# A five-layer graph network over one 4096 x 4096 matrix: loads of the GCN layer in pairs of squares, and twelve turned squares written to DRAM by a later stage

## The chip, the core and the metric

One core of a Trainium2 chip. The metric is device time in microseconds (us). The engines are TensorE (PE in the profile; PEld its weight loads), VectorE (DVE), ScalarE (ACT), GpSimd (POOL) and SyncE (SP), which here only issues DMAs. All DMAs of the core share 16 DMA engines.

## The reference, cut to what matters

`x` is 4096 x 64, `adj` 4096 x 4096 (64 MB, float32), used by every layer:

```python
for k in range(2):                                  # layer 0, two hops
    x = tanh(concat([adj @ x, x], 1) @ W[k])
deg = adj.sum(0) + 1; z = rsqrt(deg)[:, None] * (x @ W) # layer 1, GCN: adj.T
out = relu(rsqrt(deg)[:, None] * (adj.T @ z + z) + b)
terms = [x, L @ x]                                  # layer 2, Chebyshev, L = adj
for _ in range(2, 4): terms.append(2 * (L @ terms[-1]) - terms[-2])
```

Each layer is followed by a residual sum (but the hops between) and a layer norm. Layer 3 is graph attention, which the kernel does by gathering one neighbour for each row.

## The kernel before, in words

`adj` is cut into 8 x 8 **squares** of 512 x 512 (1 MB each); (i, k) is row panel i, column panel k. `adj @ v` needs a square turned (transposed), `adj.T @ v` needs it as it lies. The stages, by the names of the code:

- **HOP1**: all 64 squares are loaded as they lie, in halves of a pair (two neighbouring squares, 256 rows each, so that a DMA run is 4 KB), turned by TensorE (16 transposes a square, line 749), evacuated by ScalarE into one of four tiles (line 1110), multiplied, and most of them written turned to the DRAM tensor `turned_scratch` by ScalarE's DMA queue (`save`, line 1092): 52 squares. Squares below the diagonal do both hops' work in one multiplication (line 776).
- **HOP2**: the squares on and above the diagonal; 24 come back turned from DRAM, 12 (`is_again`) are loaded as they lie, turned again and then written.
- **PULL**, `adj.T @ z` for the squares on and above the diagonal (`pull_row`, line 821), row by row between the rows of HOP2, as soon as that row's `z` is ready. Squares that were turned again in HOP2 are still in their slots; the other 24 are loaded, one square at a time (2 KB runs, line 656).
- **COLUMN**, `adj.T @ z` for the 28 squares below the diagonal (`pull_column`, line 833), column 6 first, column 0 last, 2 KB runs. As columns are finished, `pulled_rows(k)` and VectorE's `norm_pulled(k)` make the rows `y2` of panel k.
- **BELOW**, the part of `adj @ y2` below the diagonal (`multiply_below`, line 801). For k of 1 and more the squares come turned from DRAM (21). The seven squares of column 0 are still there from COLUMN, and `swap` turns them in place: 16 transposes into four banks (line 938), four copies back by ScalarE (line 1202).
- **CHEB1, CHEB2, CHEB3**: 36 turned squares each, from DRAM (line 653); squares off the diagonal do two products in one multiplication in CHEB1 and CHEB2.

Loads go into an arena of 14 **slots** of 1 MB: ten for the ring, and four that HOP1 and HOP2 use for turned tiles and that are free for loads from COLUMN on. `places` (module level) walks the fixed list of loads in order of first use and gives each load the slot whose last use comes first. SyncE issues the loads in that order, and before each one `await_slot` waits until the slot's last user has been multiplied (or pulled, or turned). So one load that waits for its slot holds all that come behind it.

Of the kernel before, what the change touches and what calls it, by code (L numbers as in the profile page):

```python
# [12 lines left out]
P = 128  # L13
# [27 lines left out]

HOP1, HOP2, PULL, COLUMN, BELOW, CHEB1, CHEB2, CHEB3 = range(8)
# [4 lines left out]
S_H1, S_H2, S_GCN, S_ONE, S_C3 = range(5)  # L47
# [25 lines left out]

def is_early(i, k):

    return i > 3 or (k - i) % 2 == 0
# [12 lines left out]
def is_kept(stage, i, k):  # L89
    return k < i or is_early(i, k) if stage == HOP1 else not is_early(i, k)  # L90
# [57 lines left out]
def sequence():  # L148
# [8 lines left out]
    seq += column_pulls(6) + column_pulls(5) + column_pulls(4) + pulls(ROW_ORDER[HOP2][-1])  # L157
    seq += column_pulls(3) + column_pulls(2) + column_pulls(1) + belows(6) + belows(5) + belows(4)
    seq += column_pulls(0) + belows(3) + belows(2) + belows(1) + belows(0)
# [13 lines left out]
def last_scan(load):  # L173

    if len(load) == 4:
        return max(SCAN_NO[HOP1, load[1], k] for k in (2 * load[2], 2 * load[2] + 1))
    return SCAN_NO.get(load)


def is_paired(stage, i, k):  # L180

    return stage == HOP1 and (i > 0 or k > 1)


def loads_of(item):
# [3 lines left out]
    if is_paired(*item):  # L189
        return [(HOP1, i, c // 2, half) for half in range(2)]  # L190
# [4 lines left out]
    return [item]  # L195

# [116 lines left out]
def bank_order():  # L313
# [13 lines left out]
    rows += [("pulled", k) for k in range(PANELS - 1, -1, -1)]  # L327
# [35 lines left out]
def build(nc, x, adj, w_hop, w_gcn, b_gcn, w_cheb, w_gat, att_self, att_neigh, b_gat, out):  # L363
    ctx = ExitStack()
    with ctx:
# [9 lines left out]
        turned_dram = nc.dram_tensor("turned_scratch", [PANELS, PANELS, P, TILE], F32, kind="Internal")  # L375
        feats_dram = nc.dram_tensor("feats_scratch", [N, F], F32, kind="Internal")
# [18 lines left out]
        stack = sb("stack", [P, 5, F])  # L395
# [64 lines left out]
        swapped_back = sem("swapped_back")  # L460
        summed = sem("summed")
# [83 lines left out]
        def lying(square, m):  # L545

            if not is_paired(*square):
                return slot_of(SLOT[square])[:, m, :]
            _, i, k = square
            start = SLOT[HOP1, i, k // 2, m // 2] * TILE + (2 * (m % 2) + k % 2) * PANEL  # L550
            return arena[:, start:start + PANEL]

        def tile_of(square):

            return slot_of(RING + tile_slot(square) if square in TURN_NO else SLOT[square])

# [58 lines left out]
        def _(sp):  # L615
            def await_slot(square):
# [13 lines left out]
                else:  # L630
                    sp.wait_ge(multiplied, MULT_NO[user] + 1)
                if last_scan(gone) is not None:
                    sp.wait_ge(scanned, last_scan(gone) + 1)

            def load(square):
                await_slot(square)
                if len(square) == 4:
                    _, i, c, half = square
# [6 lines left out]
                if stage in (HOP1, PULL) or square in TURN_NO:  # L645
                    source = adj[i * PANEL:(i + 1) * PANEL, k * PANEL:(k + 1) * PANEL]
                elif stage == COLUMN:
                    source = adj[k * PANEL:(k + 1) * PANEL, i * PANEL:(i + 1) * PANEL]
# [79 lines left out]
        def _(pe):  # L728
# [24 lines left out]
            def await_tile(square, b):  # L753
                if square not in TURN_NO:
                    have(square)
# [3 lines left out]
            def multiply(square, slot):  # L759
# [11 lines left out]
                for b in range(PB):  # L771
                    if b % 2 == 0:
                        await_tile(square, b + 1)
                    tile = tile_of(square)[:, b, :]
# [8 lines left out]
            def multiply_below(item):  # L783
# [10 lines left out]
                for b in range(PB):  # L794
                    for r in held:
                        square = (BELOW, k, r) if k else (COLUMN, k, r)
                        have(square)
                        if k == 0 and b == 0:
                            pe.wait_ge(swapped_back, PB * r)
                        lone = len(held) == 1  # L800
                        ins = pe.matmul(bank[side(b if lone else r), :], vectors[:, k * PB + b, 0, :],  # L801
                                        slot_of(SLOT[square])[:, b, :], start=(b <= lone), stop=(b >= PB - 1 - lone))
                ins.then_inc(multiplied, 1)

            def pull_row(i):

                pe.wait_ge(z_ready, ROW_ORDER[HOP2].index(i) + 1)
                for item in pulls(i):
# [7 lines left out]
                    held = loads_of(item)  # L816
# [926 lines left out]
```

## Time and profile before

| | |
|---|---|
| median of 3 runs | 1043.7 us (1041.61 to 1045.08) |
| the profiled execution | 1043.66 us, span 1041.8 us |
| TensorE | busy 927.4 us (89%), mean granted clock 0.964 |
| DMA | 375.64 MB, mean 361 GB/s |
| VectorE, ScalarE, GpSimd | busy 47%, 25%, 7% |

The times are the median over runs and one profiled execution whose span is the profile's time axis: it starts at the first instruction. The stages follow each other on that axis: HOP1 up to 317 us, HOP2, PULL and COLUMN up to some 586 us, the rest of BELOW up to 642.5 us, CHEB1 and CHEB2 up to 892 us, CHEB3 to 972 us, then the gather and the last norm. A TensorE that is called busy is not one at its peak: multiplications are pipelined and their ends are modelled.

### The profile page before, as it was taken

What the parts mean: (1) busy time and instruction counts of PE and PEld (TensorE: products, weight loads), DVE (VectorE), ACT (ScalarE), POOL (GpSimd) and SP (SyncE); (2) the same over time, 40 slices, a digit from 0 to 9 for tenths busy, and PEclk for the clock granted to TensorE, in tenths of its full rate; (3) what the DMA queues carried; (4) which work ended last, traced back from release to release, by engine and by line L of the source; (5) the groups of instructions that cost most, each with busy time, mean ns of one, the idle gap of its engine ahead of it and who ended that gap; (6) DMA issues with size and microseconds to landing.
All of it is one profiled execution on the core that took longest, in us unless ns stands there. A gap on an engine that the chain in (4) does not pass through costs nothing.

```text
span 1041.8 us, 11917 instructions
## 1 busy us (share of the span) xinstructions
PE 927.4 (89%) x4290; PEld 457.8 (44%) x4290; DVE 485.1 (47%) x1313; ACT 261.8 (25%) x709; POOL 74.6 (7%) x88
## 2 busy tenths in 40 slices
PE   5999999998999999898788899999999999999600
PEld 4565665665665434333223353444444444334300
DVE  6786856666531535435256433342124211455545
ACT  3676655554544412211000130000000000000000
POOL 4000000000000000000000010111102200000173
PEclk9999999999999999999999999999999999999855
DMA  9999999999999999999999999999989998995012
GB/s 308 398 417 419 420 421 420 422 422 420 423 420 403 375 393 400 408 412 391 387 387 406 409 418 421 421 388 348 349 294 361 368 353 318 372 422 211 17 37 44
DMA packets 99599, 375.64 MB, mean 361 GB/s; under 512 B 19344, under 2 KB 19408, under 8 KB 71760
## 3 DMA queue, kind: packets, MB, share of 16 engines
q1 hardware_dynamic: 86352, 297.81, 73.7%
q10 hardware_dynamic: 9216, 67.11, 15.3%
q0 software_dynamic: 3968, 9.90, 2.9%
q8 instruction: 36, 0.59, 0.2%
q14 instruction: 27, 0.22, 0.1%
HBM read 305.59 MB, written 69.21 MB: 360 GB/s over the span
## 4 chain that ended last, share of the span: by engine, by line
PE 77%; DMA 13%; POOL 3%; DVE 3%; issue 3%; ACT 0%; SPq 0%; POOLq 0%; DVEq 0%; ACTq 0%
PE pe_far L776 28%; PE pe_near L779 18%; DMA arena<-in_adj_dram 13%; PE pe_turn L749 10%; PE pe_rows L857 4%; POOL vectors L722 3%; PE pe_more L749 3%; PE pe_far L779 2%; PE pe_far L821 2%; PE pe_more L821 2%; PE pe_turn L801 2%; PE pe_near L801 2%; PE pe_flip L850 1%; PE pe_rows L1026 1%; PE pe_turn L938 1%
## 5 line engine op out<-in xcount | busy, mean ns | idle before, releaser
L776 PE MATMUL pe_far<-arena,vectors 128*128 128x512 f32 x672 | 296.9, 595 | 0.6 <-DVE vectors L1580 0.5
L779 PE MATMUL pe_near<-arena,vectors 128*64 128x512 f32 x880 | 212.3, 608 | 7.6 <-ACT half_sums L1135 5.0
L776 PEld LDWEIGHTS pe_far<-arena,vectors 128*128 128x128 f32 x672 | 124.9, 191 | 143.3 <-issue 142.3
L1313 DVE MAX8 top<-arena 128x8 f32<-128x512 f32 x256 | 158.3, 681 | 61.7 <-DMA arena<-in_adj_dram 58.4
L1110 ACT ACTIVATE arena<-pe_turn 128x512 f32<-128x512 f32 x240 | 137.1, 595 | 138.2 <-PE pe_turn L749 137.0
L749 PE MATMUL pe_turn<-ident,arena 128*128 128x128 f32 x960 | 124.6, 281 | 16.9 <-issue 9.6
L749 PEld LDWEIGHTS pe_turn<-ident,arena 128*128 128x128 f32 x960 | 109.3, 144 | 59.0 <-issue 47.6
L779 PEld LDWEIGHTS pe_near<-arena,vectors 128*64 128x64 f32 x880 | 56.1, 137 | 111.2 <-issue 84.0
L712 POOL DMA_INDIRECT pulled_sums<-in_adj_dram,cut_no_u x32 | 30.5, 952 | 793.0 <-DVE vectors L1305 586.6
L1567 DVE TENSOR_TENSOR sums<-pe_far,sums 64x512 f32<-64x512 f32 x14 | 9.6, 683 | 150.4 <-PE pe_far L776 150.4
L833 PE MATMUL pe_turn<-arena,vectors 128*64 128x512 f32 x224 | 54.0, 603 | 14.0 <-DMA arena<-in_adj_dram 13.9
L749 PE MATMUL pe_more<-ident,arena 128*128 128x128 f32 x256 | 40.2, 281 | 0.0
L821 PE MATMUL pe_more<-arena,vectors 128*64 128x512 f32 x152 | 38.6, 595 | 1.3 <-DMA arena<-in_adj_dram 1.3
L1110 ACT ACTIVATE arena<-pe_more 128x512 f32<-128x512 f32 x64 | 38.7, 605 | 0.4 <-PE pe_more L749 0.3
L1110 ACT ACTIVATION_READ_ACCUMULATOR arena<-pe_turn 128x1 f32 x192 | 38.7, 202 | 0.1
L821 PE MATMUL pe_far<-arena,vectors 128*64 128x512 f32 x136 | 34.1, 596 | 4.5 <-DMA arena<-in_adj_dram 2.9
L1385 DVE TENSOR_TENSOR sums<-sums,half_sums 64x512 f32<-64x512 f32 x16 | 11.0, 686 | 56.8 <-ACT sums L1137 56.6
L833 PEld LDWEIGHTS pe_turn<-arena,vectors 128*64 128x64 f32 x224 | 14.4, 136 | 49.6 <-DMA arena<-in_adj_dram 29.6
L857 PEld LDWEIGHTS pe_rows<-stack,sums 128*128 128x128 f32 x192 | 23.8, 194 | 22.8 <-issue 22.8
L722 POOL DMA_INDIRECT vectors<-feats_scratch,neighbour_u x32 | 32.7, 1021 | 9.9 <-issue 9.4
L749 PEld LDWEIGHTS pe_more<-ident,arena 128*128 128x128 f32 x256 | 31.5, 146 | 0.0
L857 PE MATMUL pe_rows<-stack,sums 128*128 128x64 f32 x192 | 26.8, 283 | 4.2 <-issue 2.4
(180 smaller groups left out, 679.5 us busy)
## 6 DMA issues: line engine op xcount, KB each, us to landing
arena<-turned_scratch SPq DMA_DIRECT2D x153, 1024.0 KB, 10.2
arena<-in_adj_dram SPq DMA_DIRECT2D x128, 1024.0 KB, 18.3
turned_scratch<-arena ACTq DMA_DIRECT2D x64, 1024.0 KB, 8.4
vectors<-in_x_dram SPq DMA_DIRECT2D x8, 128.0 KB, 14.1
feats_scratch<-below SPq DMA_DIRECT2D x8, 128.0 KB, 3.0
out_dram<-shared SPq DMA_DIRECT2D x4, 256.0 KB, 2.6
pulled_sums<-in_adj_dram,cut_no_u POOLq DMA_INDIRECT x32, 7.9
vectors<-feats_scratch,neighbour_u POOLq DMA_INDIRECT x32, 2.4
```

The costliest lines, as they stand in the source:

```text
L712: pool.indirect_dma_start(cuts[:, b % CUTS, :], None, adj_cuts, bass.IndirectOffsetOnAxis(cut_no_u[:, b:b + 1], 0))\
L722: pool.indirect_dma_start(attended[:, b, :], None, feats_dram[:, :], bass.IndirectOffsetOnAxis(neighbour_u[:, b:b + 1], 0))\
L749: ins = pe.transpose(turn_bank(use)[:, m * P:(m + 1) * P], lying(square, m)[:, b * P:(b + 1) * P], ident[:, :])
L776: ins = pe.matmul(bank[:, :], vectors[:, k * PB + b, slot:slot + 2, :].rearrange("p a f -> p (a f)"), tile, start=(first and b == 0), stop ...
L779: ins = pe.matmul(bank[side(b), :], vectors[:, k * PB + b, slot, :], tile, start=(first and b < 2), stop=(last and b >= 2))
L801: ins = pe.matmul(bank[side(b if lone else r), :], vectors[:, k * PB + b, 0, :], slot_of(SLOT[square])[:, b, :], start=(b <= lone), stop=( ...
L821: ins = pe.matmul(bank[side(m if lone else square[2]), :], z[:, i * PB + m, :], slot_of(SLOT[square])[:, m, :], start=(m <= lone), stop=(m ...
L833: ins = pe.matmul(bank_of(square)[side(m), :], z[:, r * PB + m, :], slot_of(SLOT[square])[:, m, :], start=(r == k + 1 and m < 2), stop=(r ...
L857: ins = pe.matmul(pe_rows[:, b, 0:width], source[:, b * P:(b + 1) * P], w, start=(e == 0), stop=(e == len(terms) - 1))
L1110: act.activation(tile_of(square)[:, b, :], turn_bank(use)[:, :], ACT.Copy, accum_out=total if square[0] == HOP1 else None).then_inc(evacua ...
L1313: ins = dve.max(top8[:, m, :], lying(square, m))
L1385: ins = dve.tensor_tensor(to, to, half_of(stage, i)[half, :], ALU.add)
```

## The change

Three things, by the code. (1) HOP2's squares that are turned again are now whole pairs (`AGAIN`: rows 0 and 1 columns 4 to 7, rows 2 and 3 columns 6 and 7, again 12), and they, PULL and COLUMN are all loaded as halves of a pair, in 4 KB runs. Odd rows of PULL take the square left of the diagonal with them, so COLUMN has 24 squares, pulled in 12 pairs, column pair 2 first and pair 0 last. (2) The 12 squares of rows 2 to 7 in columns 0 and 1 (`is_swapped`) are no longer written by HOP1. COLUMN's loads of them stay in their 12 slots, `swap` turns all twelve in place between the products of BELOW, and ScalarE's queue then writes them to a new tensor, `swapped_scratch`, from which CHEB2 loads them. (3) A slot that held such a square is free only when its write is done.

Counted by the lists of both kernels: loads of `adj` 128 before and after (1 MB each); loads of turned squares 153 before, 136 and 12 of `swapped_scratch` after; writes 64 before, 52 and 12 after, HOP1's share 52 before and 40 after. Swaps 7 before, 12 after.

```diff
+AGAIN = {0: (2, 3), 1: (2, 3), 2: (3,), 3: (3,)}
 def is_early(i, k):
-    return i > 3 or (k - i) % 2 == 0
+    return k // 2 not in AGAIN.get(i, ())
...
 def is_kept(stage, i, k):
-    return k < i or is_early(i, k) if stage == HOP1 else not is_early(i, k)
+    if stage == HOP1:
+        return k < i and not is_swapped(k, i) or k >= i and is_early(i, k)
+    return not is_early(i, k)
+
+def is_swapped(k, r):
+    return k < 2 and r > 1
...
-def column_pulls(k):
-    return [(COLUMN, k, r) for r in range(k + 1, PANELS)]
+def column_pulls(c):
+    return [(COLUMN, c, r) for r in range(PANELS - 1, 2 * c + 1, -1)]
...
+SWAPS = [(k, r) for c in range(1, QUARTERS) for k in (1, 0) for r in (2 * c, 2 * c + 1)]
+Y2_ORDER = (6, 5, 4, 3, 2, 1, 0, 7)
...
     if stage == PULL:
-        return [(HOP2 if is_again(i, k) else PULL, i, k) for k in pair(i, c)]
+        return halves(PULL, i, c)
+    if stage == COLUMN:
+        return halves(COLUMN, c, i)
+    if stage == CHEB2 and c < i and is_swapped(c, i):
+        return halves(CHEB2, i, c // 2)
     if stage == BELOW:
-        return [(BELOW, i, r) if i else (COLUMN, i, r) for r in pair(i + 1, c)]
+        return [load for r in pair(i + 1, c)
+                for load in (halves(COLUMN, r, i // 2) if is_swapped(i, r) else [(BELOW, i, r)])]
...
+                if gone[0] == COLUMN and gone[2] == 0:
+                    sp.wait_ge(swapped_stored[gone[1]], 32)
...
-            pull_column(6)
-            pull_column(5)
-            pull_column(4)
+            pull_column(column_pulls(2))
+            pull_column(column_pulls(1)[:-1])
             pull_row(ROW_ORDER[HOP2][-1])
...
+            pull_column(column_pulls(0)[5:])
             below_rows(6)
             below_rows(5)
             pulled_rows(2)
             below_rows(4)
+            swap(0)
             pulled_rows(1)
+            below_rows(3, ((1,), (2,)))
             pulled_rows(0)
-            below_rows(2, (4, 5, 6))
-            below_rows(1, (7,))
-            below_rows(0)
+            below_rows(2, ((3,), (4,), (5,)))
+            pulled_rows(7)
+            below_rows(1, ((6, 7), (8, 9), (10,)))
+            below_rows(0, ((11,),))
...
+            for n, (k, r) in enumerate(SWAPS):
+                act.wait_ge(swapped, PB * (n + 1))
                 for b in range(PB):
+                    act.activation(lying((COLUMN, r, k), b), swap_bank(b)[:, :], ACT.Copy).then_inc(swapped_back, 1)
+                if k == 0 and r % 2 == 1:
+                    act.wait_ge(swapped_back, PB * (n + 1))
+                    for row in (r - 1, r):
+                        for half in range(2):
+                            at = SLOT[COLUMN, row, 0, half] * TILE
+                            act.dma_start(swapped_dram[row, half], arena[:, at:at + TILE]).then_inc(swapped_stored[row], 16)
```

SyncE's loads of BELOW before, the first 13 of the 21 (the seven loads of `in_adj_dram` between them are column 0 of COLUMN); `multiplied` is raised by a product of BELOW or a Chebyshev stage, `pulled` by one of PULL or COLUMN:

```order
L653 DMA arena<-turned_scratch 128x2048 [waits stored3,pulled] x2
L653 DMA arena<-turned_scratch 128x2048 [waits stored1,pulled]
L653 DMA arena<-turned_scratch 128x2048 [waits stored3,pulled]
L653 DMA arena<-turned_scratch 128x2048 [waits stored2,pulled]
L653 DMA arena<-turned_scratch 128x2048 [waits stored0,pulled]
L656 DMA arena<-in_adj_dram 128x4x512 [waits pulled] x7
L653 DMA arena<-turned_scratch 128x2048 [waits stored3,pulled]
L653 DMA arena<-turned_scratch 128x2048 [waits stored1,multiplied] x2
L653 DMA arena<-turned_scratch 128x2048 [waits stored3,multiplied] x2
L653 DMA arena<-turned_scratch 128x2048 [waits stored2,multiplied]
```

And in the changed kernel, the last loads of COLUMN (line 680) and behind them the first 12 of the 16 of BELOW (line 691):

```order
L680 DMA arena<-in_adj_dram 128x2x1024 [waits pulled] x20
L691 DMA arena<-turned_scratch 128x2048 [waits stored3,pulled] x2
L691 DMA arena<-turned_scratch 128x2048 [waits stored1,multiplied]
L691 DMA arena<-turned_scratch 128x2048 [waits stored3,multiplied]
L691 DMA arena<-turned_scratch 128x2048 [waits stored2,multiplied]
L691 DMA arena<-turned_scratch 128x2048 [waits stored0,multiplied]
L691 DMA arena<-turned_scratch 128x2048 [waits stored3,multiplied]
L691 DMA arena<-turned_scratch 128x2048 [waits stored1,multiplied] x2
L691 DMA arena<-turned_scratch 128x2048 [waits stored3,multiplied] x2
L691 DMA arena<-turned_scratch 128x2048 [waits stored2,multiplied]
```

Before, the first seven loads of BELOW wait for a pull, so they can be issued ahead of any product of BELOW, and the 21 loads use seven slots; after, two wait for a pull and the other fourteen for a product of BELOW. By `places` in the changed kernel, the twelve slots of COLUMN pair 0 are in use until the products of BELOW with k of 1 and 0, so all 16 loads of BELOW share the two slots that are left, 10 and 11.

TensorE's order there, before, from the last pull of COLUMN on (line 833 a pull, 857 a projection, 801 a product of BELOW, 938 a swap, whose other two rows are left out after the first one):

```order
L833 MATMUL pe_turn<-arena,vectors 64x512 x28
L857 MATMUL pe_rows<-stack,pulled_sums 128x64 x4
L938 MATMUL pe_far<-ident,arena 128x128 x4
L938 MATMUL pe_more<-ident,arena 128x128 x4
L938 MATMUL pe_turn<-ident,arena 128x128 x8
L801 MATMUL pe_near<-arena,vectors 64x512 x8
...
L801 MATMUL pe_turn<-arena,vectors 64x512 x8
```

and after, with the lines of the changed kernel (877 a pull, 901 a projection, 842 a product of BELOW, 981 a swap):

```order
L877 MATMUL pe_turn<-arena,vectors 64x512 x8
L842 MATMUL pe_near<-arena,vectors 64x512 x4
L842 MATMUL pe_turn<-arena,vectors 64x512 x8
L901 MATMUL pe_rows<-wb,pulled_sums 128x64 x4
L842 MATMUL pe_far<-arena,vectors 64x512 x4
L842 MATMUL pe_more<-arena,vectors 64x512 x8
L981 MATMUL pe_far<-ident,arena 128x128 x4
L981 MATMUL pe_more<-ident,arena 128x128 x4
L981 MATMUL pe_turn<-ident,arena 128x128 x8
L901 MATMUL pe_rows<-wb,pulled_sums 128x64 x4
L842 MATMUL pe_near<-arena,vectors 64x512 x8
```

Column 0 of COLUMN, which stood behind the products of BELOW with k from 6 to 4, now stands ahead of all products of BELOW, and twelve swaps in place of seven stand between them.

## Rows read from the trace of the kernel before

**Rows 1.** Windows, one stage each: busy time by engine (instructions), granted clock, DMA share, GB/s.

```profile
0.00:317.00 317.00, 300.08 (x1630) 185.38 (x1632) 201.69 (x488) 178.52 (x552) 11.04 (x23) 0.98 1.02 409
317.00:368.00 51.00, 49.14 (x284) 24.30 (x282) 17.47 (x75) 19.71 (x38) 0.00 (x0) 1.00 1.00 389
368.00:586.00 218.00, 191.63 (x902) 73.75 (x900) 99.61 (x290) 26.41 (x49) 0.00 (x0) 1.00 1.04 398
586.00:642.50 56.50, 55.71 (x314) 27.01 (x310) 20.91 (x55) 15.05 (x29) 3.08 (x3) 1.00 1.01 420
642.50:892.00 249.50, 246.18 (x748) 110.43 (x750) 68.42 (x144) 14.54 (x25) 27.39 (x29) 1.00 0.94 356
```

**Rows 2.** Windows: 4 KB loads with writes in HOP1, then 2 KB loads alone.

```profile
60.00:160.00 100.00, 100.00 (x599) 61.75 (x598) 70.26 (x171) 64.87 (x202) 0.00 (x0) 1.00 1.02 419
480.00:537.00 57.00, 47.19 (x210) 17.02 (x207) 23.32 (x71) 2.78 (x5) 0.00 (x0) 1.00 1.05 387
```

**Rows 3.** Timeline of PE, first instruction after a gap: start, length, idle before.

```profile
177.38 1.50 PE L749 MATMUL pe_turn<-ident,arena 128*128 128x128 f32 x12 [1.62 <-issue]
248.52 1.55 PE L749 MATMUL pe_turn<-ident,arena 128*128 128x128 f32 x12 [2.90 <-issue]
...
574.80 1.94 PE L833 MATMUL pe_turn<-arena,vectors 128*64 128x512 f32 x8 [1.69 <-DMA arena<-in_adj_dram]
```

**Rows 4.** Windows around two gaps, of 2.90 us at 245.6 and of 1.69 us at 573.1.

```profile
246.00:248.00 2.00, 0.00 (x0) 0.00 (x0) 0.00 (x0) 0.00 (x0) 0.00 (x0) 1.00 1.01 422
...
250.00:252.00 2.00, 2.00 (x7) 1.40 (x6) 1.93 (x5) 1.69 (x6) 0.00 (x0) 0.50 1.03 418
252.00:254.00 2.00, 2.00 (x4) 0.72 (x3) 1.91 (x4) 0.00 (x0) 0.00 (x0) 0.69 1.06 420
...
575.00:577.00 2.00, 1.74 (x8) 0.29 (x4) 1.81 (x4) 0.00 (x0) 0.00 (x0) 1.00 1.05 386
```

**Rows 5.** Timeline of SP: issue of PULL's load (0, 0) and of its neighbour.

```profile
367.75 1.08 SPq L656 DMA_DIRECT2D arena<-in_adj_dram  x2
```

**Rows 6.** Chain of waits, from the end of COLUMN on: start, length, what.

```profile
585.60 1.94 PE pe_turn L833 x8
587.54 1.04 PE pe_rows L857 x8
...
594.23 0.59 PE pe_far L938 x4
594.82 0.44 PE pe_more L938 x4
595.25 0.87 PE pe_turn L938 x8
...
629.67 1.72 PE pe_near L801 x8
631.39 3.43 PE pe_turn L801 x16
...
641.74 0.70 DVE below L1492
```

**Rows 7.** DMA issues in the stretch 770 to 772 us: count, KB, us to landing.

```profile
arena<-turned_scratch SPq DMA_DIRECT2D x1, 1024.0 KB, 4.8
```

**Rows 8.** Timeline of ACT in one swap, copies back.

```profile
596.16 0.60 ACT L1202 ACTIVATE arena<-pe_far 128x512 f32<-128x512 f32 x1 [3.73 <-PE pe_turn L938]
596.66 0.59 ACT L1202 ACTIVATE arena<-pe_more 128x512 f32<-128x512 f32 x1
597.13 1.09 ACT L1202 ACTIVATE arena<-pe_turn 128x512 f32<-128x512 f32 x2
```

**Rows 9.** Timeline of VectorE, first and last step of one `norm_pulled`, panel 7.

```profile
515.82 0.42 DVE L1476 TENSOR_TENSOR spare<-pe_rows,dinv 128x256 f32<-128x256 f32 x1 [0.47 <-PE pe_rows L857]
...
521.41 0.43 DVE L1305 TENSOR_TENSOR vectors<-spare,root_y 128x256 f32<-128x256 f32 x1
```

**Rows 10.** Timeline of PE, first product of CHEB1.

```profile
642.48 1.94 PE L779 MATMUL pe_near<-arena,vectors 128*64 128x512 f32 x8 [0.79 <-DVE below L1492]
```

More of the change, by code:

```diff
@@ L44 @@
 W_H1A, W_H1X, W_H2A, W_H2X, W_GCN, W_C0, W_C1, W_C2, W_C3, W_GAT = range(10)
-S_H1, S_H2, S_GCN, S_ONE, S_C3 = range(5)
+S_H1, S_H2, S_ONE, S_C3 = range(4)
 S_EVEN, S_ODD, S_C2 = range(3)
@@ L173, in last_scan @@
 def last_scan(load):
-    if len(load) == 4:
+    if len(load) == 4 and load[0] == HOP1:
         return max(SCAN_NO[HOP1, load[1], k] for k in (2 * load[2], 2 * load[2] + 1))
@@ L180, in is_paired @@
 def is_paired(stage, i, k):
-    return stage == HOP1 and (i > 0 or k > 1)
+    return stage == HOP1 and (i > 0 or k > 1) or stage == HOP2 and is_again(i, k)
+SWAPS = [(k, r) for c in range(1, QUARTERS) for k in (1, 0) for r in (2 * c, 2 * c + 1)]
+Y2_ORDER = (6, 5, 4, 3, 2, 1, 0, 7)
 def loads_of(item):
@@ L326, in bank_order @@
     rows.append(("hop2", ROW_ORDER[HOP2][-1]))
-    rows += [("pulled", k) for k in range(PANELS - 1, -1, -1)]
+    rows += [("pulled", k) for k in Y2_ORDER]
     for i in ROW_ORDER[CHEB1]:
@@ L460, in build @@
         swapped_back = sem("swapped_back")
+        swapped_stored = [sem(f"swapped_stored{r}") for r in range(PANELS)]
         summed = sem("summed")
@@ L545, in lying @@
         def lying(square, m):
-            if not is_paired(*square):
+            stage, i, k = square
+            if (stage, i, k) in SLOT:
                 return slot_of(SLOT[square])[:, m, :]
-            _, i, k = square
-            start = SLOT[HOP1, i, k // 2, m // 2] * TILE + (2 * (m % 2) + k % 2) * PANEL
+            start = SLOT[PULL if stage == HOP2 else stage, i, k // 2, m // 2] * TILE + (2 * (m % 2) + k % 2) * PANEL
             return arena[:, start:start + PANEL]
@@ L637, in load @@
                 if len(square) == 4:
-                    _, i, c, half = square
+                    stage, i, c, half = square
+                    if stage == CHEB2:
+                        sp.wait_ge(swapped_stored[i], 32)
+                        sp.dma_start(arena[:, SLOT[square] * TILE:(SLOT[square] + 1) * TILE], swapped_dram[i, half])\
+                            .then_inc(loaded[SLOT[square]], 16)
+                        return
                     rows, two = i * PANEL + half * (PANEL // 2), 2 * PANEL
@@ L644, in load @@
                 stage, i, k = square
-                if stage in (HOP1, PULL) or square in TURN_NO:
+                if stage == HOP1:
                     source = adj[i * PANEL:(i + 1) * PANEL, k * PANEL:(k + 1) * PANEL]
-                elif stage == COLUMN:
-                    source = adj[k * PANEL:(k + 1) * PANEL, i * PANEL:(i + 1) * PANEL]
                 else:
@@ L754, in await_tile @@
                 if square not in TURN_NO:
-                    have(square)
+                    for load in loads_of(square):
+                        have(load)
                 else:
@@ L1423, in raise_diagonal @@
             def raise_diagonal(i):
-                square = PULL, i, i
-                dve.wait_ge(loaded[SLOT[square]], 16 * LOADS[square])
-                start = SLOT[square] * TILE
-                own = arena[:, start:start + PB * (PANEL + P)].rearrange("p (m n) -> p m n", m=PB)[:, :, 0:P]
-                dve.tensor_tensor(own, own, ident[:, :].unsqueeze(1).to_broadcast([P, PB, P]), ALU.add)\
-                    .then_inc(diagonal_raised, 1)
+                for half, load in enumerate(halves(PULL, i, i // 2)):
+                    dve.wait_ge(loaded[SLOT[load]], 16 * LOADS[load])
+                    start, step = SLOT[load] * TILE + i % 2 * PANEL + 2 * half * P, 2 * PANEL + P
+                    own = arena[:, start:start + 2 * step].rearrange("p (m n) -> p m n", m=2)[:, :, 0:P]
+                    ins = dve.tensor_tensor(own, own, ident[:, :].unsqueeze(1).to_broadcast([P, 2, P]), ALU.add)
+                ins.then_inc(diagonal_raised, 1)
             def add_pulled(i):
```

160 lines of the change are left out of this document (76 added, 84 removed).

## The prediction

> **What bounds the kernel now.** I read the windows by stage first. Up to 642.5 us the DMA share never falls under 1.00, but TensorE is busy 300 of 317 us in HOP1, 49 of 51 us after it, 192 of 218 us from 368 to 586 us, and 55.7 of 56.5 us from there to CHEB1 [rows 1]. So HOP1 and the last part of BELOW are TensorE's, with DMA full beside it; the 218 us of PULL and COLUMN are DMA's. From 642.5 us on TensorE is busy 246 of 249.5 us and DMA has slack (0.94). What a load costs I read from its rate: a square is 1.049 MB, so 2.50 us at the 419 GB/s of HOP1's 4 KB loads and writes, and 2.71 us at the 387 GB/s of 2 KB loads alone [rows 2]; the turned squares run at 420, in the stage from 586 us on [rows 1]. That is what one costs in a full queue. One that has the DMA engines to itself takes 4.8 us from issue to landing [rows 7], so its first 2.3 us can't be had from bandwidth. And I read which gaps lower TensorE's clock: after 2.90 us of idling the granted clock was 0.50 in one stretch of 2 us and 0.69 in the next, that is 1.2 GHz for some 3.3 us, while after gaps of 1.62 and 1.69 us it stayed at 2.4 GHz [rows 3, 4].
>
> **HOP1, the writes that leave it.** Twelve writes fewer are 30 us of DMA at 2.50 us, in a stage that TensorE bounds. They return TensorE's gaps there, 1.62 and 2.90 us [rows 3], and about 1.6 us that the low clock behind the second took. I take 6 us; if those gaps are no late loads, 0. The freed bandwidth can't be stored up, since the ten slots of the ring limit how far loads run ahead.
>
> **PULL and COLUMN, up to the last load of COLUMN.** Before, PULL's load (0, 0) is issued at 367.75 us [rows 5] and the last load of COLUMN has landed when its pull starts at 585.60 us [rows 6]: 217.8 us for 75 loads and 5 writes. By the rates, 54 loads of 2 KB runs at 2.71, 21 turned squares and 5 writes at 2.50 and 2.3 us for the last landing give 213.6 us; 4 us are left over as stalls. After, the same place comes 6 us earlier, at 362 us, and from it to the last load of COLUMN there are 70 loads and 4 writes (six squares of BELOW no longer stand before it). The 4 KB runs appear before only mixed with writes, so their rate alone isn't shown; the nearest rows are 419 and, as the other bound, 387. I take 419, since the writes mixed in move at a like rate: 74 x 2.50 + 2.3 = 187 us. TensorE has about 171 us of products, pulls, turns and projections in that time, 91% of it where it had 85% of 218, so I double the stalls to 9 us (bounds 4 and 15). COLUMN's last load lands at 362 + 187 + 9 = 558 us. At 387 for its 54 loads of `adj` it would be 569 us.
>
> At this place a rule speaks against the first part of the change. The Trainium skill, "DMA: Bandwidth & Descriptors", Specifications, asks only for 512 B a transfer for line rate; by that 2 KB and 4 KB runs are alike and the 569 us hold. The trace, with 387 and 419, does not bear it out.
>
> **BELOW, through two slots.** This is where I expect the loss. With twelve slots held, 16 loads of BELOW go through slots 10 and 11, two of them ahead, fourteen each behind a product of BELOW. That product is 1.72 us for a single square and 3.43 us for a pair [rows 6], 1.9 and 3.6 us with its start. A load waited for alone lands after 4.8 us, the second of two issued together after 4.8 + 2.5 = 7.3 us. By the order of the list there are eight rounds, each from a product's end to the next product's end that frees a slot: (5,7), then a pair: 4.8 + 3.6 = 8.4; (4,5), single: 6.7; (4,7), pair: 8.4; (3,4) and (3,5): 7.3 + 3.6 = 10.9; (3,6) and (3,7): 10.9; (2,3), single: 6.7; (2,5): 8.4; (2,6) and (2,7): 10.9. The sum is 71.3 us. Swaps 0 to 4, 1.9 us each [rows 6], and three projections lie in those waits and cost nothing; without the waits they would cost 13 us. VectorE's `norm_pulled`, 6 us from first to last step [rows 9], has two rounds or more for each panel that is asked for, so `y2` is not late.
>
> TensorE idles in these waits. Where no swap stands in a wait, or one of 1.9 us in a wait of 4.8 to 7.3 us, more than 2.8 us of idling remain: five or six times. Each then costs some 2 us at 1.2 GHz [rows 4]: 11 us (bounds 0, and 24 if the clock stays at 1.2 GHz all through, which doubles the rounds' 24 us of products).
>
> After swap 3 ScalarE's queue writes 4 MB. They share the engines with the loads of the last two rounds; 10 us of writes beside 7.5 us of loads I count at 5 us (bounds 0 and 10).
>
> **The tail, up to CHEB1.** Behind the last round stand swaps 5 to 11 (13.3 us), six pairs (20.6), one single (1.7) and a projection (1.0). Two swaps back to back, or a product that needs the swap just done, wait for ScalarE's copies, 2.3 us a swap [rows 8]: four such places, 1.2 us where only a bank is awaited and up to 2.6 where all are, 6 us. VectorE's last addition takes 0.7 us [rows 6], and the first product of CHEB1 shows a gap of 0.79 us behind it [rows 10]. Together 43.4 us (bounds 40 and 50).
>
> **The sum.** The last pull of COLUMN ends 3.6 us after 558, the first product of BELOW 1.9 us later: 563.5. Rounds 71.3, clock 11, writes 5, tail 43.4: CHEB1 starts at 694 us, where before it starts at 642.5 us [rows 10]: 52 us later. Behind that I count nothing. CHEB1 starts with a cold queue, but its first seven products take 21 us on TensorE before the fourth panel row, loads come every 2.5 us, a product off the diagonal takes 3.4 us; the last 4 MB of writes fit into that, and TensorE bounds CHEB1 and CHEB2 as before. The five loads saved over the whole kernel lie in BELOW, whose loads no longer wait for bandwidth but for a round trip. The profiled execution took 1043.66 us, as much as the median of 1043.7: **1096 us**.
>
> **Rivals.** *Two slots are enough (faster).* If a load were there whenever TensorE has done the swap and projection between two products, BELOW would be TensorE's time alone: from 553 us (4 us of stalls) 3.4 for the pull, 28 squares at 1.72, 12 swaps at 1.9, four projections and 0.8, CHEB1 at 632 us, 10 us early: 1033 us. It decides where TensorE's work between a freed slot and the next product is longer than 4.8 us for one load or 7.3 us for two; a swap and a projection are 2.9. For it speaks that DMA is otherwise idle then; against it, the eight waits on `multiplied` in SyncE's order and the 4.8 us. The Trainium skill's "Trainium Kernel Development and Optimization", Best Practices, recommends double buffering to overlap DMA with compute, which two slots are; 4.8 us against 2.9 us [rows 6, 7] speak against it here.
>
> *Half of the loss.* Stalls of 4 us, no clock loss, no clash with the writes, a tail of 40: 553 + 5.5 + 71.3 + 40 = 670, 27 us late, 1071 us.
>
> *The clock stays down through the rounds.* 24 in place of 11 us: 1109 us. For it: TensorE is busy less than half of each round. Against it: swaps and projections break the gaps.
>
> *The longer runs bring nothing.* 2.71 us a load after all: 11 us more, 1107 us. That the first part of the change does not do what it says is this case. With both: 1120 us.
>
> **Chances.** The forecast with its own bounds, 1077 to 1107: 0.60. Clock down: 0.14. No gain from longer runs: 0.06. Half of the loss or somewhat less, 1050 to 1077: 0.11. Two slots are enough: 0.06, of it 0.05 faster by over 0.3% (3 us, about what a measurement of this kernel can tell from no change). About the time of before: 0.03. So faster 0.05, same 0.03, slower 0.92. The range reaches from 1064 us, into the half loss, to 1120 us, with the clock and the runs both against it; outside are the fast rival, no change, and stalls beyond my bounds.
>
> **What would show it.** Right: gaps of TensorE before products of BELOW with a load of `turned_scratch` as releaser, 3 to 7 us, eight of them; SyncE's waits for products of BELOW in place of pulls; DMA's rate far under 419 GB/s for some 110 us before CHEB1; granted clock under 1.00 there; HOP1 about 6 us shorter; the last pull of COLUMN at some 562 us; CHEB1 from there at its old length. Wrong: a last pull of COLUMN later than 575 us (the stage of PULL is then the error), rounds that add up to less than 55 us, a gap that opens in CHEB1 or CHEB2 for loads of `swapped_scratch`, or a CHEB1 that starts before 650 us.

## The result, and the profile after

The changed kernel takes 1100.4 us (median of 4 runs, 1092.1 to 1102.0) against 1043.4 us of the kernel before in the same comparison: ratio 1.0531, 95% interval 1.0475 to 1.0587, slower. The profiled execution took 1101.26 us with a span of 1099.5 us, so it stands 0.9 us above the median.

The windows by stage of the changed kernel (busy time by engine, granted clock, DMA share, GB/s), to be laid beside [rows 1]:

```profile
0.00:317.00 317.00, 297.57 (x1632) 184.24 (x1632) 201.66 (x488) 178.53 (x552) 11.04 (x23) 0.98 0.97 373
317.00:368.00 51.00, 49.14 (x292) 25.58 (x292) 16.55 (x73) 21.78 (x42) 0.00 (x0) 1.00 0.97 369
368.00:562.00 194.00, 168.22 (x815) 63.88 (x811) 74.80 (x224) 21.96 (x41) 0.00 (x0) 0.99 1.01 408
562.00:662.00 100.00, 66.22 (x255) 27.38 (x254) 30.04 (x93) 10.92 (x21) 0.00 (x0) 0.80 0.50 196
662.00:702.00 40.00, 37.83 (x220) 19.85 (x220) 10.80 (x28) 14.46 (x28) 3.08 (x3) 1.00 0.76 284
702.00:951.50 249.50, 246.18 (x748) 110.38 (x746) 68.72 (x145) 14.54 (x25) 27.41 (x29) 1.00 0.97 386
```

The last stage is CHEB1 and CHEB2; it is as long as before, to the microsecond. HOP1 has lost 36 GB/s of DMA traffic (409 to 373) and TensorE hardly notices. PULL and COLUMN are done 24 us earlier, in part because six loads of BELOW now come behind them. Then come 100 us in which no engine is full: TensorE 66%, DMA 50%, the clock at 0.80. Here they wait for each other in turn. The chain of waits through that stretch shows it (start, length, what; steps under 0.4 us are left out):

```profile
566.60 1.73 PE pe_near L842 x8
568.35 4.73 DMA arena<-turned_scratch
573.12 5.36 PE pe_turn L842 x14
578.50 4.74 DMA arena<-turned_scratch
583.37 3.25 PE pe_far L842 x8
586.64 4.75 DMA arena<-turned_scratch
591.44 6.66 PE pe_more L842 x14
...
598.53 7.62 DMA arena<-turned_scratch
606.19 6.12 PE pe_near L842 x14
...
612.74 6.84 DMA arena<-turned_scratch
619.62 6.23 PE pe_turn L842 x14
625.87 4.78 DMA arena<-turned_scratch
630.78 2.88 PE pe_near L842 x8
633.67 4.87 DMA arena<-turned_scratch
638.59 3.66 PE pe_turn L842 x14
...
642.68 13.33 DMA arena<-turned_scratch
656.05 5.07 PE pe_near L842 x14
```

It is a strict alternation: a product of BELOW (line 842) frees a slot, a load takes 4.7 to 4.9 us, the next product runs. In three rounds two loads are awaited: 7.62, 6.84 and, in the last round, 13.33 us. SyncE's own waits say the same from the other side (us in total, times, longest):

```profile
SPq L691 <- PE pe_near L842: 81.5, 6, 26.6
...
SPq L691 <- PE pe_turn L842: 36.3, 5, 12.7
```

The timeline of PE (start, length, and in brackets the idle time before) gives the places to compare with [rows 3] and [rows 10]. Before, the start has one such gap:

```profile
22.07 2.79 PE L749 MATMUL pe_turn<-ident,arena 128*128 128x128 f32 x12 [5.12 <-issue]
```

and in the changed kernel:

```profile
23.95 2.80 PE L787 MATMUL pe_turn<-ident,arena 128*128 128x128 f32 x12 [8.28 <-issue]
...
44.28 2.54 PE L787 MATMUL pe_turn<-ident,arena 128*128 128x128 f32 x12 [3.52 <-issue]
...
562.95 3.65 PE L877 MATMUL pe_turn<-arena,vectors 128*64 128x512 f32 x16 [0.39 <-DMA arena<-in_adj_dram]
...
701.69 1.94 PE L818 MATMUL pe_near<-arena,vectors 128*64 128x512 f32 x8 [0.79 <-DVE below L1533]
```

HOP1's two gaps of [rows 3] are gone, but the first gap of the start is longer and there is a second one. The last pull of COLUMN starts at 562.95 us, and CHEB1 at 701.69 us where it was 642.48 [rows 10]: 59.2 us late. Behind that point the kernel has 397.8 us left, 1.5 us less than before. So the whole loss lies between the last pull and CHEB1.

### The profile page after: what moved, and what is told of

It reads as the page before. It is cut to its first block, busy times and chain, and to the rows that moved or that the text cites. A ratio compares the mean times of both kernels' runs of the same rounds, so it can differ in the third digit from the quotient of the medians.

```text
span 1099.5 us, 12082 instructions
## 1 busy us (share of the span) xinstructions
PE 947.9 (86%) x4370; PEld 467.4 (43%) x4370; DVE 479.4 (44%) x1312; ACT 269.8 (25%) x725; POOL 74.7 (7%) x88
## 4 chain that ended last, share of the span: by engine, by line
PE 75%; DMA 16%; POOL 3%; issue 2%; DVE 2%; ACT 1%; SPq 0%; POOLq 0%; DVEq 0%; ACTq 0%
PE pe_far L815 26%; PE pe_near L818 17%; PE pe_turn L787 10%; DMA arena<-in_adj_dram 10%; DMA arena<-turned_scratch 6%; PE pe_rows L901 4%; POOL vectors L760 3%; PE pe_turn L842 3%; PE pe_more L787 3%; PE pe_far L818 2%; PE pe_near L842 2%; PE pe_far L861 2%; PE pe_more L861 1%; PE pe_flip L894 1%; PE pe_turn L877 1%
## 5 line engine op out<-in xcount | busy, mean ns | idle before, releaser
L818 PE MATMUL pe_near<-arena,vectors 128*64 128x512 f32 x880 | 209.5, 603 | 7.9 <-ACT half_sums L1178 5.0
L877 PE MATMUL pe_turn<-arena,vectors 128*64 128x512 f32 x192 | 43.6, 596 | 9.9 <-DMA arena<-in_adj_dram 9.9
L861 PE MATMUL pe_far<-arena,vectors 128*64 128x512 f32 x160 | 37.7, 614 | 6.8 <-DVE arena L1474 5.3
L842 PE MATMUL pe_turn<-arena,vectors 128*64 128x512 f32 x112 | 33.8, 683 | 9.5 <-DMA arena<-turned_scratch 9.5
L842 PE MATMUL pe_near<-arena,vectors 128*64 128x512 f32 x88 | 28.1, 728 | 15.7 <-DMA arena<-turned_scratch 15.7
L861 PE MATMUL pe_more<-arena,vectors 128*64 128x512 f32 x160 | 36.2, 595 | 3.3 <-DVE arena L1474 3.3
L1242 ACT ACTIVATE arena<-pe_far 128x512 f32<-128x512 f32 x12 | 7.2, 597 | 100.5 <-PE pe_turn L981 100.5
```

Source lines behind the costliest of these rows:

```text
L818: ins = pe.matmul(bank[side(b), :], vectors[:, k * PB + b, slot, :], tile, start=(first and b < 2), stop=(last and b >= 2))
L861: ins = pe.matmul(bank[side(k), :], z[:, i * PB + m, :], lying((PULL, i, k), m), start=(m == 0), stop=(m == PB - 1))
L877: ins = pe.matmul(bank_of(item)[side(k), :], z[:, r * PB + m, :], lying((COLUMN, r, k), m), start=(r == PANELS - 1 and m == 0), stop=(r == ...
```

## The experiments

My theory: two free slots turn the loads of BELOW into eight round trips in series; the idle time lowers the clock, and late writes lengthen the last round. The rivals: the extra swaps are the loss, the moved writes are the loss, or the pairs and their order are. Each kernel below is the changed kernel with one edit, unless it says otherwise; totals are medians, ratios are to the kernel before on the same chip.

Three stretches, each from one profile, carry most of the readings: the start of HOP1's last product, from there to the start of COLUMN's last pull, and from there to CHEB1 (us). The second is between 251.3 and 251.7 in eight of the kernels, so that stretch repeats to a few tenths. HOP1 does not: 308.0 to 312.5 us in the eight kernels with the same choice of written squares on and above the diagonal (changed, e1, e2 and e4 to e8). The third stretch moves too: the changed kernel's own four runs lie between 1092.1 and 1102.0 us, so a difference of under 10 us there, from one profile each, is told below by the rows that make it up.

| kernel | HOP1 | to last pull | to CHEB1 | total | ratio, 95% interval |
|---|---|---|---|---|---|
| changed | 311.6 | 251.4 | 138.7 | 1100.4 | 1.0531, 1.0475 to 1.0587 |
| e1, four slots | 312.4 | 251.6 | 90.6 | 1054.3 | 1.0100, 1.0067 to 1.0132 |
| e5, TensorE kept busy | 311.1 | 251.3 | 131.2 | 1093.5 | 1.0463, 1.0416 to 1.0510 |
| e7, writes in HOP1 | 311.4 | 251.5 | 128.8 | 1094.9 | 1.0507, 1.0443 to 1.0570 |
| e8, no swaps | 308.9 | 251.5 | 122.6 | 1086.7 | 1.0412, 1.0365 to 1.0458 |
| e2, eight swaps | 312.5 | 251.4 | 79.8 | 1043.1 | 1.0006, 0.9994 to 1.0018 |
| e4, pairs alone | 308.0 | 253.2 | 76.7 | 1040.4 | 0.9986, 0.9969 to 1.0003 |
| e6, 2 KB runs | 310.2 | 259.5 | 135.8 | 1106.7 | 1.0619, 1.0602 to 1.0637 |
| e9, other start | 308.3 | 251.7 | 139.2 | 1095.5 | 1.0508, 1.0489 to 1.0527 |
| x1 | 309.4 | 264.3 | 79.8 | 1054.0 | 1.0112, 1.0092 to 1.0132 |
| x2 | 309.5 | 251.5 | 80.3 | 1041.7 | 0.9986, 0.9971 to 1.0002 |
| x3 | 309.3 | 264.8 | 79.9 | 1054.8 | 1.0120, 1.0098 to 1.0141 |
| x4 | 309.2 | 252.8 | 76.6 | 1039.2 | 0.9966, 0.9949 to 0.9983 |

**Two more slots.**

```diff
+EXTRA = 2
...
-        slots = range(SLOTS if square[0] >= COLUMN else RING)
+        slots = range(SLOTS + EXTRA if square[0] == BELOW else SLOTS if square[0] >= COLUMN else RING)
...
+            if s >= SLOTS:
+                return low[:, (s - SLOTS) * PB:(s - SLOTS + 1) * PB, :]
```

> The changed kernel with two more slots for the loads of BELOW: the buffer `low`, idle between HOP2 and CHEB1, takes two squares, so four slots in all; swaps, writes and the order of the products stay. Theory (the loss is a load's round trip through two slots): with four squares ahead a pair of loads is under way while the pair before it is multiplied, so the eight gaps of the rounds shrink to what TensorE's own work leaves; from the first product of BELOW TensorE has 28 squares at 1.72 us, 12 swaps at 1.9, four projections and some 6 us of waits for copies, 81 us, and I leave 8 us of stalls: CHEB1 starts near 660 us instead of 702, total 1058 us (1050 to 1075). Rivals: if the extra swaps or the moved writes are the loss, nothing changes (1095 to 1102).

1054.3 us, and CHEB1 starts at 654.6 us. With the same twelve swaps, the same writes and the same order, 48 of the 138.7 us went. In the timeline of PE of this kernel the waits between the last pull and CHEB1 are short and most are VectorE's or ScalarE's (the product at 610.39 us reads its square from `low`):

```profile
571.43 0.64 PE L847 MATMUL pe_turn<-arena,vectors 128*64 128x512 f32 x1 [1.17 <-DMA arena<-turned_scratch]
...
610.39 0.64 PE L847 MATMUL pe_near<-low,vectors 128*64 128x512 f32 x1 [2.29 <-DVE below L1538]
...
654.61 1.94 PE L823 MATMUL pe_near<-arena,vectors 128*64 128x512 f32 x8 [0.79 <-DVE below L1538]
```

Its window from 568 to 660 us has TensorE at 83.6 of 92 us and the clock at 1.00:

```profile
568.00:660.00 92.00, 83.61 (x469) 41.75 (x466) 42.19 (x123) 26.37 (x52) 3.08 (x3) 1.00 0.87 337
```

As the cause of the whole loss, both rivals that leave the slots out fall here. What is left, 10.8 us more than e2 below, is mostly TensorE's four more swaps, 7.6 us by estimate from [rows 6]; the rest was not taken apart. The Trainium skill ("Trainium Kernel Development and Optimization", Best Practices) recommends double buffering to overlap DMA with compute. Two slots gave 4.7 us of load in a row with each product and four gave the overlap; three were not tried.

**TensorE kept busy in the waits.**

```diff
...
+                    for _ in range(WARM.get(item[1:], 0)):
+                        pe.transpose(pe_flip[:, 0:P], ident[:, :], ident[:, :])
```

> The changed kernel with dummy transposes of the identity into the bank `pe_flip` behind the products of the eight rounds, sized to fill most of each wait, so that TensorE is busy while it waits; nothing else changes. Theory: the waits themselves stay, but the products behind them run at 3.5 us a pair instead of 5.3 to 6.6: 8 to 13 us less, 1088 to 1093 us, granted clock near 1.00 from 568 to 660 us. If the slow products are not the clock's doing but come from the loads (contention), 0 us; if a dummy runs past the landing of a load, up to 3 us more.

1093.5 us, and 7.5 us less between the last pull and CHEB1. The eight products behind the waits take 30.9 us in this chain of waits, 39.2 us in the changed kernel's. The windows around the product that runs from 573.12 us, changed kernel first:

```profile
573.00:575.00 2.00, 1.88 (x6) 0.65 (x8) 0.00 (x0) 0.00 (x0) 0.00 (x0) 0.66 0.00 0
575.00:577.00 2.00, 2.00 (x8) 0.49 (x5) 0.00 (x0) 0.00 (x0) 0.00 (x0) 0.50 0.00 0
577.00:579.00 2.00, 1.47 (x6) 0.29 (x2) 0.50 (x1) 0.00 (x0) 0.00 (x0) 0.99 0.00 0
```

and the same stretch with the dummies:

```profile
573.00:575.00 2.00, 2.00 (x12) 0.71 (x9) 0.00 (x0) 0.00 (x0) 0.00 (x0) 1.00 0.00 0
575.00:577.00 2.00, 2.00 (x12) 0.97 (x10) 0.72 (x2) 0.00 (x0) 0.00 (x0) 1.00 0.00 0
577.00:579.00 2.00, 1.46 (x13) 1.21 (x11) 1.86 (x5) 0.00 (x0) 0.00 (x0) 1.00 0.83 254
```

After 3.98 us of idling the product ran at 0.50, 1.2 GHz, while DMA moved nothing at all (last column 0), so contention can't be what slowed it. With TensorE busy ahead of it, it ran at 2.4 GHz, and the next load was under way by 577 us. In three of the later rounds the dummies ended too early and the product still took 5.3 us; the granted clock from 568 to 660 us was 0.94, not 1.00. So some 7.5 us of the loss in the profiled execution are the clock's. The total says less: one run of the changed kernel took 1092.1 us without any dummies.

**Writes back in HOP1.**

```diff
-        return k < i and not is_swapped(k, i) or k >= i and is_early(i, k)
+        return k < i or is_early(i, k)
...
-                            act.dma_start(swapped_dram[row, half], arena[:, at:at + TILE]).then_inc(swapped_stored[row], 16)
```

> The twelve squares are still turned in place for BELOW (two slots left), but HOP1 writes all squares that it wrote before, the late writes from the arena are gone, and CHEB2 loads the squares from `turned_scratch`. Theory (two slots are the loss, the writes a small part): 6 us less in the last rounds, where a pair of loads took 13.3 us beside the writes, and 0 to 6 us more in HOP1, whose 12 writes are back: 1094 to 1101 us. Rival (the moved writes are the loss): CHEB1 starts near 645 us and the total is near 1045 us.

1094.9 us. The total alone does not separate it from the changed kernel, but the stretch up to CHEB1 is 9.9 us shorter. The last loads in its chain of waits:

```profile
630.98 4.70 DMA arena<-turned_scratch
...
639.82 7.07 DMA arena<-turned_scratch
```

The last pair lands after 7.07 us where it took 13.33 us beside the writes: 6.3 us. The other 3.6 us are the eight products behind the waits, 35.6 us here and 39.2 in the changed kernel; that they ran at the higher clock more often is not shown to be the edit's doing. HOP1 with its 12 writes back is not longer than in the changed kernel (311.4 and 311.6 us). As the cause of the whole loss, the moved writes are out.

**No swaps.**

```diff
-                    for n in swaps[at] if at < len(swaps) else ():
-                        swap(n)
...
-            swap(0)
...
```

> Leaves out the twelve swaps (TensorE's transposes and ScalarE's copies back), so BELOW and CHEB2 use those twelve squares unturned; loads, slots and writes stay where they are. Theory: the swaps that lie in the waits of the rounds (0 to 4) cost nothing, those of the tail (5 to 11) 13.3 us and their waits for copies some 6 us: 15 to 20 us less, 1080 to 1085 us, with the eight gaps of the rounds still there and longer. Rival (the swaps are the loss): the whole 57 us go, 1043 us or less.

1086.7 us. This kernel leaves out the swaps and multiplies those squares unturned, so only its time is of use. The stretch is 16.2 us shorter: 16.3 less in the tail, nothing in the rounds, which take 92.9 us for 92.8. All twelve swaps, 12 x 1.9 = 23 us of TensorE's work, are worth 16 us: those in the rounds are hidden, those of the tail are not. The gaps of the rounds stay.

**Eight swaps, and none.** Only rows 4 to 7, or no row at all, in `is_swapped` and `SWAPS`:

```diff
-    return k < 2 and r > 1
+    return k < 2 and r >= 4
...
```

> Eight of the twelve squares (panel rows 4 to 7) are turned in place, the other four are written by HOP1 and loaded by BELOW as before; so 20 loads of BELOW go through 6 slots instead of 16 through 2. Theory: 20 loads are 50 us, TensorE's work in BELOW is 28 x 1.72 + 8 x 1.9 + 4 + 6 us of waits = 74 us, a load is always ahead: CHEB1 at 640 to 645 us, total 1041 us (1035 to 1052). Rival (the loss goes by the number of squares turned in place, not by slots): two thirds of it stay, near 1080 us.

> The first part of the change alone: pairs in 4 KB runs, the written squares chosen by columns, but no square is turned in place for BELOW (in the kernel before there were some, here none), HOP1 writes all 52 and BELOW loads all 28 squares below the diagonal through 14 slots. Theory (longer runs bring bandwidth, the two slots were the loss): COLUMN's last pull ends at 562 to 567 us as in the changed kernel, then 28 loads at 2.50 us, 70 us, bound BELOW, since TensorE's own work there is 56 us: CHEB1 near 640 us, total 1039 us (1033 to 1048), DMA near 1.00 up to CHEB1 and no gap over 3 us in BELOW. Rival (the longer runs bring nothing): 11 us more, 1050 us. Rival (the pairs or their order are the loss): well over 1060 us.

1043.1 and 1040.4 us, both within 0.3% of before. Going from twelve squares to eight frees four slots and takes 59 us off; going from eight to none takes 3 more. So the loss does not go by the square: it comes when too few slots are left. And the pairs with their order cost nothing.

**2 KB runs outside HOP1.** Same slots and waits, two whole squares for two halves of a pair:

```diff
...
+                    if stage != HOP1:
+                        sp.dma_start(slot_of(SLOT[square]),
+                                     adj[i * PANEL:(i + 1) * PANEL, (2 * c + half) * PANEL:(2 * c + half + 1) * PANEL]
+                                     .rearrange("(m p) j -> p m j", p=P)).then_inc(loaded[SLOT[square]], 16)
+                        return
...
```

> The changed kernel, but outside HOP1 the pairs of `adj` are loaded as two whole squares in 2 KB runs, into the same slots and with the same waits. Theory (the run length sets the rate): the 54 loads of PULL and COLUMN take 2.71 instead of 2.50 us, the last pull of COLUMN ends some 11 us later than in the changed kernel, 1111 us (1106 to 1116), and the rate between 480 and 537 us falls from 415 to near 387 GB/s. Rival (run lengths over 512 B are alike): the rate stays, 1100 us.

1106.7 us, 8.1 us more from HOP1's last product to the last pull. The window that holds only loads of `adj`, in the changed kernel:

```profile
480.00:537.00 57.00, 48.39 (x222) 16.92 (x218) 12.58 (x32) 2.80 (x5) 0.00 (x0) 0.99 1.03 409
```

and with 2 KB runs:

```profile
480.00:537.00 57.00, 46.44 (x198) 15.79 (x194) 12.55 (x30) 2.20 (x4) 0.00 (x0) 0.94 1.05 387
```

387 GB/s is exactly the rate of before [rows 2]. The 4 KB runs alone have 409, not the 419 of the mixed stretch that I took: 2.71 - 2.56 = 0.15 us a load, 54 loads of PULL and COLUMN, 8.1 us. The Trainium skill ("DMA: Bandwidth & Descriptors", Specifications) asks for 512 B a transfer for line rate. 387 against 409 with the same slots and waits do not agree.

**The start.** Which squares of row 0 HOP1 writes:

```diff
-AGAIN = {0: (2, 3), 1: (2, 3), 2: (3,), 3: (3,)}
+AGAIN = {0: (1, 3), 1: (2, 3), 2: (3,), 3: (3,)}
```

> The changed kernel with another choice for panel row 0: HOP1 writes the squares of columns 0 and 2 (squares 0, 1, 4, 5) and PULL loads the others, instead of columns 0 and 1 (squares 0 to 3); so the third and fourth write leave some 8 us later, not back to back with the first loads. Theory (the back-to-back writes take the bandwidth of the first loads and so eat the 6 us that HOP1 was to gain): the second gap of the start, 2.6 to 4.0 us in all runs of the changed kernel's order so far, shrinks to under 1.5 us, with the slow stretch behind it some 3 to 6 us less: 1094 to 1097 us. Rival (the gap is the loads' own, or the launch's): it stays, 1100 us.

1095.5 us; its interval and that of the changed kernel overlap, so the total doesn't tell. The gap moved from 44 to 50 us and shrank only to 2.10 us, more than I expected. What the writes do there is seen better in x1 below.

**Candidates.** Four squares in place (rows 6 and 7), with other choices of written squares:

```diff
-AGAIN = {0: (2, 3), 1: (2, 3), 2: (3,), 3: (3,)}
+AGAIN = {0: (1, 2, 3), 1: (2, 3), 2: (3,)}
...
-    return k < 2 and r > 1
+    return k < 2 and r >= 6
...
```

(x1; x2 has `{0: (1, 3), 1: (1, 3), 2: (3,), 3: (3,)}`, x3 `{0: (1, 2, 3), 1: (1, 3), 2: (3,)}`.)

> A candidate to beat both: four of the twelve squares (panel rows 6 and 7) are turned in place, so 24 loads of BELOW go through ten slots; and of panel row 0 HOP1 writes only squares 0 and 1 (row 3 is written whole instead, the number of writes is the same). Theory: 24 loads are 60 us, TensorE's work in BELOW 28 x 1.72 + 4 x 1.9 + 4 + 6 us of waits = 66 us: 66 to 70 us from COLUMN's last pull, 3 to 6 us less than without any square turned in place (73.1); with row 0's two writes gone from the start its second gap of 2.6 to 4.0 us vanishes or moves behind: total 1031 us (1026 to 1038), faster than before by 0.5 to 1.5%. Rival (a load must land before each product anyway, so that the four squares bring nothing, and the start is the launch's own): 1040 us, the same as before.

> The same four squares turned in place, and in panel rows 0 and 1 HOP1 writes columns 0 and 2 instead of 0 and 1, so that a pair of written squares stands between two pairs that aren't. Theory: as with row 0 alone, where the gap shrank to 2.1 us and came 6 us later, 3 us less; in row 1 the writes are apart too, so less of a gap: 1033 us (1028 to 1040). Rival: 1040 us.

> The same four squares turned in place; of panel row 0 HOP1 writes only squares 0 and 1, and of row 1 columns 0 and 2; row 3 is written whole. Theory (a square that is loaded and written takes 5.0 us of DMA and 3.8 us of TensorE, so a start with few writes lets the loads get ahead): no gap behind the first one, HOP1 some 5 us shorter than in the changed kernel: 1030 us (1025 to 1037). Rival: 1040 us.

All three missed: 1054.0, 1041.7 and 1054.8 us. The timeline of PE of x1:

```profile
23.12 2.79 PE L787 MATMUL pe_turn<-ident,arena 128*128 128x128 f32 x12 [7.10 <-issue]
...
178.39 1.50 PE L787 MATMUL pe_turn<-ident,arena 128*128 128x128 f32 x12 [2.83 <-issue]
```

Without row 0's two writes the second gap of the start is gone, so it was made by them; but one of 2.83 us opens at 178 us, and HOP1 ends where it does in others. What is lost is behind it: 264 us to the last pull instead of 251. From 317 to 368 us DMA moved 323 GB/s there, where the changed kernel has 369; why the new order of HOP2 leaves DMA idle wasn't tried.

x2's miss is the one to learn from: four squares less to load brought nothing. Its timeline of ScalarE shows where they went:

```profile
601.39 1.86 ACTq L1248 DMA_DIRECT2D swapped_scratch<-arena  x4
```

The four late writes leave in the middle of BELOW, so 24 loads and 4 writes are again 28 transfers. Its window from 568 to 640 us has DMA full:

```profile
568.00:640.00 72.00, 62.48 (x310) 26.23 (x310) 38.76 (x118) 8.26 (x16) 3.08 (x3) 0.98 1.01 423
```

So the last kernel is x2 with the writes of e7, all in HOP1.

> The kernel with four squares turned in place and the written columns of rows 0 and 1 apart (the one that came out like the kernel before), but HOP1 writes all 52 squares again and CHEB2 loads the four from `turned_scratch`, so no write leaves during BELOW. Theory (in those kernels DMA is full during BELOW, 421 to 423 GB/s, because each load saved by a square turned in place comes back there as its late write: 24 loads and 4 writes are the 28 transfers of the kernel without swaps): now 24 loads, 60 us, and TensorE's 62 us bound BELOW: from the first waited-for product of BELOW to CHEB1 64 to 68 us instead of 73.0; HOP1, which TensorE bounds, takes the four writes for 0 to 2 us. Total 1035 us (1031 to 1040). Rival (writes on the other queue cost the loads nothing, the stretch is bound by TensorE and VectorE): 1042 us, with 73 us from that product to CHEB1.

1039.2 us, ratio 0.9966 (0.9949 to 0.9983): the one version whose interval lies under the kernel before, by a third of a per cent. It overlaps that of e4 (0.9969 to 1.0003) and, narrowly, that of x2, so that four squares kept in place gain anything over none is not shown. From the first product of BELOW that waited for a load to CHEB1 it takes 69.2 us against x2's 73.0; I had 64 to 68. The direction fits in these two executions, the size was off: e4 with no swap at all has 69.4 there, so loads were not the only limit left.

## Why the prediction held, and where it did not

Forecast 1096 us, measured 1100.4. By its own steps:

- **HOP1: this step failed.** "Twelve writes fewer" were to "return TensorE's gaps there", 6 us. HOP1's last product starts at 311.57 us, 0.7 us earlier than before (312.23). Two things hide in that. First, the gaps did go, but not through the missing writes. From 160 us on, the kernel before, the changed kernel and e7, which writes all 52 squares again:

```profile
160.00:317.00 157.00, 152.48 (x764) 93.24 (x764) 86.71 (x202) 82.10 (x257) 0.00 (x0) 0.99 1.02 421
160.00:317.00 157.00, 157.00 (x809) 96.79 (x807) 92.19 (x224) 86.61 (x269) 0.00 (x0) 1.00 0.95 367
160.00:317.00 157.00, 157.00 (x809) 96.75 (x808) 92.31 (x224) 86.45 (x269) 0.00 (x0) 1.00 1.02 423
```

  TensorE has no gap in e7 with DMA as full as before. What e7 and the changed kernel share in HOP1, and the kernel before doesn't have, is the choice of squares of panel rows 0 to 3 that are written; why that closes the gaps was not traced. Second, the start took back what they gave. One and the same group of transposes, in the same three kernels:

```profile
60.12 1.48 PE L749 MATMUL pe_turn<-ident,arena 128*128 128x128 f32 x12
66.04 1.48 PE L787 MATMUL pe_turn<-ident,arena 128*128 128x128 f32 x12
65.83 1.48 PE L783 MATMUL pe_turn<-ident,arena 128*128 128x128 f32 x12
```

  The changed kernel is 5.9 us late there; from there to HOP1's last product it needs 245.5 us where the kernel before needed 252.1, 6.6 us less. All eight kernels with this choice need 245.5, with 40 writes, 44 or 52, so their whole spread is the start's. That the freed writes' 6 us came so near the 6.6 was luck. The loss at the start comes from the pairs: they decide which squares are written, so those of row 0 stand together. ScalarE's writes of the changed kernel leave at

```profile
12.41 0.34 ACTq L1135 DMA_DIRECT2D turned_scratch<-arena  x1
...
25.94 0.33 ACTq L1135 DMA_DIRECT2D turned_scratch<-arena  x1
...
30.54 0.33 ACTq L1135 DMA_DIRECT2D turned_scratch<-arena  x1
...
34.30 0.33 ACTq L1135 DMA_DIRECT2D turned_scratch<-arena  x1
```

  where before the next ones after 12.95 us came at 29.79, 37.32 and 44.85. By [rows 2] a square that is loaded and written is 5.0 us of DMA, against some 3.8 us of TensorE, and at the start nothing is loaded ahead: a gap of 2.6 to 4.5 us at 42 to 45 us in all eight kernels with this order, none there in x1 and x3. The prediction counted the writes, not where the remaining ones stand, and put nothing on the start.
- **PULL and COLUMN: right in sum, by luck in its parts.** 196 us forecast from the issue of PULL's load (0, 0) to the landing of the last load; 368.95 to 562.8, 193.9 us. Two sizes in it were off against each other: 4 KB runs go at 409 GB/s (e6), which is 54 x 0.06 = 3 us more, and the stalls were 3 us, not 9. It began at 368.95 us, 7 us behind the forecast's 362, as HOP1 had not become shorter.
- **BELOW through two slots: right, and shown by e1 and e2.** Eight rounds, single loads 4.7 to 4.9 us as [rows 7] has it. From the first product's end at 568.3 us to the last round's at 661.1 they took 92.8 us; forecast were 71.3 + 11 + 5 = 87.3. TensorE's gaps there are 1.1 to 8.9 us, not 3 to 7, as swaps and projections fill parts of the waits.
- **Clock: right in kind, mis-sized.** 11 us forecast. Against the 3.65 and 1.94 us that the same groups take at full clock, the products of the rounds lost 13 us, seven of the eight a part of it; e5 took 7.5 us of the stretch back.
- **Late writes: 5 us forecast, 6.3 us measured** (13.33 against 7.07 us in e7).
- **Tail: 43.4 us forecast, 40.6 measured; behind CHEB1: 0 forecast, 1.5 us less.** No gap opened for `swapped_scratch`.

CHEB1 was forecast at 694 us and came at 701.7: 5 us of that were there before the first round, 5.5 came in the rounds, 3 were given back in the tail. So the total, 4 us off, is nearer than its steps. Of the rivals, "two slots are enough" and "the longer runs bring nothing" are refuted by the change's own chain of waits and by e6. "The clock stays down" was nearer in size than I gave it credit for (13 of its 24 us).

What stays open: the first gap of the start is 4.3 to 8.9 us in kernels that begin alike, and nothing here tells why. Nor is it traced why the choice of written squares closes HOP1's two later gaps. And e4 reaches CHEB1 from HOP1's last product in 330 us, as before, though it loads 28 squares in BELOW where before loaded 21; the 8 us of the longer runs pay for half of that, the rest I did not trace.

## What to carry to other kernels

A buffer that is kept for later use is taken from the loads. Count, for the stretch in which it is held, the slots left over and the work between a slot's release and its next use; here one load's round trip was longer than that work, and the saved transfers cost more than they brought. Two more slots took the loss from 5% to 1%, and giving up four of the twelve squares took it away. And a transfer that is saved in a stage and made up for by a write in the same stage is not saved there: x2's four late writes stood in for its four loads.

## What the runs showed of the hardware that was not expected

- The run length alone moved the rate of loads: 387 GB/s with 2 KB runs, 409 GB/s with 4 KB runs, same kernel, same slots, same window.
- A pair of 1 MB loads landed after 13.33 us while 4 MB of writes from ScalarE's queue were under way, and after 7.07 us without them: the loads that were waited for were not served first.
- Idling of 4 us, with no other traffic on DMA, was followed by a product at 0.50 of the clock; filling the wait with dummy transposes kept the next product at 1.00.
